# Denominators copied between two exponentials, three raw and swapped buffers, means in three bf16 parts, and one projected quarter behind the last run

**Profile.** One profiled execution on the slowest core, in us unless ns is written; L12 is line 12 of the kernel. 1 busy time (PEld: TensorE's weight loads), 2 busy tenths in 40 slices (PEclk: granted clock), 3 DMA queues, 4 the chain that ended last, 5 costly groups with the idle time before them and its releaser, 6 DMA issues.

```text
span 2200.5 us, 35562 instructions; the slowest of 8 cores (2178.2 to 2200.5 us)
## 1 busy us (share of the span) xinstructions
PE 1980.3 (90%) x11474; PEld 948.2 (43%) x11474; DVE 1304.9 (59%) x1753; ACT 901.5 (41%) x1255; POOL 30.4 (1%) x61
## 2 busy tenths in 40 slices
PE   3798898989898999886897789999999999999997
PEld 2544354445354455431233334444444444444443
DVE  5456566657666666641346646555477776664666
ACT  2354454545454555677571144444333232000004
POOL 0000000000000000001000000000000000000000
PEclk9899899999999999997998989999999999999999
DMA  8578788778888777749112089988699888434533
GB/s 228 146 184 212 205 228 228 227 211 240 231 241 222 228 212 216 231 149 173 41 39 96 20 301 340 347 305 306 212 339 353 306 305 288 172 135 134 186 140 153
DMA packets 108144, 469.27 MB, mean 213 GB/s; under 512 B 13504, under 2 KB 30656, under 8 KB 75072
## 3 DMA queue, kind: packets, MB, share of 16 engines
q1 hardware_dynamic: 99616, 432.82, 59.8%
q0 software_dynamic: 8208, 34.08, 9.3%
q10 hardware_dynamic: 144, 0.11, 0.0%
HBM read 480.46 MB, written 8.39 MB: 222 GB/s over the span
## 4 chain that ended last, share of the span: by engine, by line
PE 72%; DMA 13%; DVE 6%; issue 4%; ACT 3%; SPq 1%; DVEq 0%; ACTq 0%; POOL 0%; POOLq 0%
PE pS L825 18%; PE pU L678 10%; PE pS L866 6%; PE pU L687 6%; DMA STG<-x_rest 5%; PE pAV L825 4%; PE pDN L825 4%; DMA STG<-w_t 4%; PE pU L713 4%; PE pAV L777 4%; PE pU L866 3%; PE pS L754 3%; PE pU L697 3%; PE pDN L784 2%; PE pAV L866 2%
## 5 line engine op out<-in xcount | busy, mean ns | idle before, releaser
L825 PE MATMUL pS<-X,WT 128*128 128x512 bf16 x1888 | 414.5, 380 | 2.2 <-ACT X L1257 1.3
L1047 DVE TENSOR_SCALAR WT<-FS,ST 128x2048 bf16<-128x2048 f32 x130 | 167.2, 1286 | 231.5 <-DMA FS<-w_t 90.5
L1300 ACT ACTIVATE EX<-pS,CF 128x1024 bf16<-128x1024 f32 (+1 forms) x320 | 297.6, 988 | 13.1 <-PE pS L754 12.7
L678 PE MATMUL pU<-XL,WQK 128*128 128x512 bf16 x1232 | 290.3, 390 | 2.1 <-ACT XL L1195 2.1
L825 PEld LDWEIGHTS pS<-X,WT 128*128 128x128 bf16 x1888 | 185.0, 98 | 226.1 <-issue 5.3
L1334 ACT ACTIVATE JK<-FS 128x2048 bf16<-128x2048 f32 x88 | 168.2, 1911 | 271.2 <-DMA FS<-w_t 268.9
L678 PEld LDWEIGHTS pU<-XL,WQK 128*128 128x128 bf16 x1232 | 119.6, 100 | 152.0 <-issue 30.2
L687 PE MATMUL pU<-WV,XL 128*128 128x256 bf16 x1536 | 182.4, 279 | 1.7 <-ACT RAW L1215 1.7
L1050 DVE TENSOR_TENSOR WT<-WT,LQ 128x2048 bf16<-128x2048 bf16 x132 | 161.8, 1225 | 14.1 <-DVE LQ L1048 0.5
L1048 DVE TENSOR_SCALAR LQ<-FS,ST 128x2048 bf16<-128x2048 f32 x130 | 166.4, 1280 | 0.0
L687 PEld LDWEIGHTS pU<-WV,XL 128*128 128x128 bf16 x1536 | 151.8, 100 | 32.9 <-issue 10.9
(11 more groups left out here) (141 smaller groups left out, 2028.4 us busy)
## 6 DMA issues: line engine op xcount, KB each, us to landing
FS<-w_t SPq DMA_DIRECT2D x218, 1024.0 KB, 7.8
STG<-x_rest SPq DMA_DIRECT2D x104, 512.0 KB, 6.6
STG<-x_rest_t SPq DMA_DIRECT2D x104, 512.0 KB, 5.8
STG<-w_t SPq DMA_DIRECT2D x88, 512.0 KB, 7.1
XI<-x_loc SPq DMA_DIRECT2D x12, 1024.0 KB, 11.0
ROT<-RAW SPq DMA_DIRECT2D x160, 64.0 KB, 3.3
WV<-wv_t POOLq DMA_DIRECT2D x8, 1024.0 KB, 12.8
WQK<-wq_t POOLq DMA_DIRECT2D x16, 512.0 KB, 9.5
```

Of the source, the lines that this page charges most:

```text
L678: ins = t.matmul(dst[:, :], w[:, dc * 128:(dc + 1) * 128], xl(dc, c0, c0 + 512), start=(dc == 0), stop=(dc == 15))
L825: ins = t.matmul(FB[n % 6], wtile(i)[:, dc * 128:(dc + 1) * 128], x2(dc, th), start=(dc == 0), stop=(dc == 15))
L1047: sig(v.tensor_scalar(WT[i % 4][:, :], src, RG(m), 0.5, ALU.mult, ALU.is_gt), v_own)
L1300: sig(s.activation(ex3(st)[:, :, c0:512], pS[k][:, :].rearrange("p (h q) -> p h q", h=2)[:, :, c0:512], AF.Exp, bias=BL(kt) if a < 15 else ...
```

**Old kernel.**

- time, median of 3 (lowest to highest): 2208.63 us (2203.95 to 2402.36)
- the profiled execution: 2202.11 us, span of its slowest core 2200.5 us
- spans of the 8 cores: 2178.2 to 2200.5 us
- TensorE (PE) busy: 1980.3 us, 90%
- VectorE (DVE) busy: 1304.9 us, 59%
- ScalarE (ACT) busy: 901.5 us, 41%
- mean granted TensorE clock, slowest core: 0.955
- HBM read: 480.46 MB, 222 GB/s over the span with the writes

**Task.**

```python
def layernorm(x): return (x - mean(x)) / sqrt(var(x) + 1e-5)

# x: (8192, 2048) f32; 32 heads of 64; heads 0..29 local, 30 and 31 global
def attention(x, Wq, Wk, Wv, Wo, bo):
    q, k, v = heads(x @ Wq.T), heads(x @ Wk.T), heads(x @ Wv.T)
    q, k = rope(q), rope(k)                # x*cos + rotate_half(x)*sin
    # local: blocks of 1024 queries, keys from 512 before the block, causal
    # global: all keys up to the query, causal
    out = softmax(q @ k.T / 8 + mask) @ v
    return out @ Wo.T + bo

def ternary(w): return clip(round(w / (mean(abs(w)) + 1e-8)), -1, 1)
def ffn(x, w1, w2, w3):                    # w1, w2: (5632, 2048), w3: (2048, 5632)
    return (sigmoid(x @ ternary(w1).T) * (x @ ternary(w2).T)) @ ternary(w3).T

x = x + layernorm(attention(layernorm(x), ...))
x = x + layernorm(ffn(layernorm(x), ...))
```

**Patch.** Denominators: ScalarE copies pDN to RCP in f32 between the two exponentials of the next block, VectorE splits RCP into DH and DL afterwards, and TensorE's next run waits for the copies of values and denominators only. Raw and swapped buffers are three each. The mean of a chunk is split into three bf16 parts by four VectorE operations and broadcast by six bf16 products; means (MB) and foreign rotary tables (GT) have one buffer each, and the mean stands one chunk ahead in the plan. The first four projected tiles are spread at 8 slots each, their last quarter (3, 3) behind the last run. For the last four, the scaling by the inverse deviation moves to ScalarE. The first weight loads wait for later row tiles, the feed-forward loads have another order, and three of their first four are issued earlier.

```diff
-        put(stat_slot(xs, k) + 2, "m", (k,))
+        put(xs[k - 1][0] if k else stat_slot(xs, k) + 2, "m", (k,))
...
             if tc < 4:
-                put(G1 + 2 + 7 * tc + (0, 2, 4, 5)[hs], "o", (tc, hs), 2)
+                if (tc, hs) == (3, 3):
+                    put(NB + 1, "o", (tc, hs))
+                else:
+                    put(G1 + 2 + 8 * tc + 2 * hs, "o", (tc, hs), 2)
...
-        e = G1 + 2 + 7 * tc + 6 if tc < 4 else NB + 3 + 4 * (tc - 4) + 3
+        e = G1 + 2 + 8 * tc + 7 if tc < 3 else NB + 1 if tc == 3 else NB + 3 + 4 * (tc - 4) + 3
...
+        rawb = lambda j, W: RAW2[:, 0:W] if j % 3 == 2 else RAW[:, (j % 3) * 512:(j % 3) * 512 + W]
+        rotb = lambda j, W: ROT2[:, 0:W] if j % 3 == 2 else ROT[:, (j % 3) * 512:(j % 3) * 512 + W]
...
         for j in range(NF):
-            if j >= 2:
-                FORD.append(("q", 0, j))
+            if j + 2 < NF:
+                FORD.append(("q", 0, j + 2))
             FORD.append(("a", 1, j))
...
-        fs = lambda i: FS[:, (i % 4) * 2048:(i % 4) * 2048 + 2048]
+        fs = lambda i: FS[:, ((i + 2) % 4) * 2048:((i + 2) % 4 + 1) * 2048]
...
 # SyncE: swap
-                if j >= 2:
-                    y.wait_ge(v_rp, j - 1)
+                if j >= 3:
+                    y.wait_ge(v_rp, j - 2)
...
+                for c in range(NCH):
+                    if b == (XS[c - 1][1] + 4 if c else 0):
+                        if c:
+                            y.wait_ge(v_rp, ROPE_N[USER[("x", c - 1)]] + 1)
+                        y.dma_start(GT[:, :], d_tr.ap()[c]).then_inc(l_gt, 16)
...
 # SyncE, behind the last run
+            fstage(0)
             for tc in range(5, 8):
...
-            y.wait_ge(v_r1, 8)
+            y.wait_ge(v_r1, 7)
+            fstage(2)
+            fstage(3)
             y.wait_ge(v_x2, 8)
             y.wait_ge(a_u, EV_N[USER[("w", 7, 1)]])
...
+            y.wait_ge(v_u, EV_N[USER[("o", 7, 3)]])
+            fstage(1)
+            for i in range(4, len(FORD)):
+                y.wait_ge(*f_free(i - 4))
+                fstage(i)
...
 # GpSimd, start
-            g.wait_ge(l_x[0], 16)
+            g.wait_ge(l_x[1], 16)
             vload(0)
+            g.wait_ge(l_x[2], 16)
             wload(WORD[0])
+            g.wait_ge(l_x[3], 16)
             wload(WORD[1])
-            g.wait_ge(v_xn, 8)
+            g.wait_ge(v_xn, 11)
...
 # TensorE
-                    t.wait_ge(v_av, u[1] + 1)
+                    t.wait_ge(v_dl, u[1] + 1)
...
                     for k in range(2):
-                        ins = t.matmul(dst[:, k * 128:(k + 1) * 128],
-                                       MV(c)[:, 2 * k:2 * k + 1].to_broadcast([128, 128]), IDF,
-                                       start=True, stop=True)
+                        t.matmul(dst[:, k * 128:(k + 1) * 128],
+                                       MP(c, k, 0), IDE, start=True, stop=False)
+                        t.matmul(dst[:, k * 128:(k + 1) * 128], MP(c, k, 1), IDE,
+                                 start=False, stop=False)
+                        ins = t.matmul(dst[:, k * 128:(k + 1) * 128], MP(c, k, 2), IDE,
+                                       start=False, stop=True)
...
                 if first and r:
                     t.wait_ge(v_av, r)
+                    t.wait_ge(a_dh, r)
...
 # VectorE: item, after the statistics of a chunk
+                        mean = MV(c).rearrange("p (t m) -> p m t", t=2)[:, 0, :]
+                        own()
+                        sig(v.tensor_copy(MPC(c, 0), mean), v_own)
+                        own()
+                        sig(v.tensor_tensor(MRE(0), mean, MPC(c, 0), ALU.subtract), v_own)
+                        own()
+                        sig(v.tensor_copy(MPC(c, 1), MRE(0)), v_own)
+                        own()
+                        sig(v.tensor_tensor(MPC(c, 2), MRE(0), MPC(c, 1), ALU.subtract), v_mp)
...
 # VectorE: residual
-                sig(v.tensor_scalar(ap[:, :], ap[:, :], FV(0)[:, 0:1], FRS(0), ALU.subtract, ALU.mult),
-                    v_own)
                 v.wait_ge(l_xr, 16 * (tc + 1))
-                own()
+                if tc < 4:
+                    sig(v.tensor_scalar(ap[:, :], ap[:, :], FV(0)[:, 0:1], FRS(0), ALU.subtract,
+                                        ALU.mult), v_own)
+                    own()
...
-                    sig(v.tensor_copy(AVC[:, :], pAV[:, :]), v_own)
+                    sig(v.tensor_copy(AVC[:, :], pAV[:, :]), v_av)
                     v.wait_ge(a_dh, r + 1)
-                    sig(v.tensor_tensor(DL[:, :], pDN[:, :], DH[:, :], ALU.subtract), v_av)
+                    sig(v.tensor_copy(DH[:, :], RCP[:, :]), v_own)
+                    own()
+                    sig(v.tensor_tensor(DL[:, :], RCP[:, :], DH[:, :], ALU.subtract), v_dl)
...
 # ScalarE
                 elif u[0] == "m":
                     c = u[1]
-                    if c >= 2:
-                        s.wait_ge(v_it, ITEM_N[("d", c - 2, 3)] + 1)
+                    if c >= 1:
+                        s.wait_ge(v_it, ITEM_N[("d", c - 1, 3)] + 1)
...
+            def denominators(b):
+                if 1 <= b <= NB and BLOCKS[b - 1][5]:
+                    r = BLOCKS[b - 1][0]
+                    s.wait_ge(t_av, b)
+                    if r:
+                        s.wait_ge(v_at, r)
+                    sig(s.activation(RCP[:, :], pDN[:, :], AF.Copy), a_dh)
...
+                        if k == 1:
+                            denominators(b)
                         sc = 1.0
...
-                if 1 <= b <= NB and BLOCKS[b - 1][5]:
-                    r = BLOCKS[b - 1][0]
-                    s.wait_ge(t_av, b)
-                    if r:
-                        s.wait_ge(t_u, USER[("bc", r - 1)] + 1)
-                    sig(s.activation(DH[:, :], pDN[:, :], AF.Copy), a_dh)
...
+                        if tc >= 4:
+                            own()
+                            sig(s.activation(ST[:, 234:235], ST[:, 233:234], AF.Copy, scale=FRS(0)),
+                                a_own)
+                            own()
+                            sig(s.activation(ap[:, :], ap[:, :], AF.Identity, bias=ST[:, 234:235],
+                                             scale=FRS(0)), a_o)
```

More of the change, by code:

```diff
@@ L297, in build_nc @@
         SL = at("SL", T0 + 31744, 1536, BF16)
-        GT = at("GT", T0 + 34816, 1024, BF16)
+        GT = at("GT", T0 + 34816, 512, BF16)
+        RAW2 = at("RAW2", T0 + 35840, 512, BF16)
         AVC = at("AVC", T0 + 36864, 512, F32)
@@ L303, in build_nc @@
         VT = at("VT", T0 + 43008, 512, BF16)
-        MB = at("MB", T0 + 44032, 512, F32)
+        MB = at("MB", T0 + 44032, 256, F32)
+        ROT2 = at("ROT2", T0 + 45056, 512, BF16)
         CB = at("CB", T0 + 46080, 416, BF16)
@@ L328, in build_nc @@
         BG = lambda kt: CF[:, 12 + kt:13 + kt]
-        IDF = CF[:, 76:204]
+        MPB = ST[:, 236:248].bitcast(BF16)
+        MPC = lambda c, j: MPB[:, (c % 2) * 6 + 2 * j:(c % 2) * 6 + 2 * j + 2]
+        MP = lambda c, k, j: MPB[:, (c % 2) * 6 + 2 * j + k:(c % 2) * 6 + 2 * j + k + 1
+                                 ].to_broadcast([128, 128])
+        MRE = lambda j: ST[:, 248 + 2 * j:250 + 2 * j]
         ONEF = ST[:, 232:233].to_broadcast([128, 128])
@@ L389, in build_nc @@
         l_stg = [sem("l_stg%d" % i) for i in range(4)]
-        l_rot = [sem("l_rot0"), sem("l_rot1")]
-        l_gt = [sem("l_gt0"), sem("l_gt1")]
+        l_rot = [sem("l_rot0"), sem("l_rot1"), sem("l_rot2")]
+        l_gt = sem("l_gt")
         l_wo = sem("l_wo")
@@ L426, in build_nc @@
         v_it = sem("v_it")
+        v_mp = sem("v_mp")
         v_st = sem("v_st")
@@ L431, in build_nc @@
         v_av = sem("v_av")
+        v_dl = sem("v_dl")
         v_at = sem("v_at")
@@ L522, in swap @@
                 W = 256 if USERS[n][0] == "x" else 512
-                raw = RAW[:, (j % 2) * 512:(j % 2) * 512 + W]
-                rot = ROT[:, (j % 2) * 512:(j % 2) * 512 + W]
+                raw = rawb(j, W)
+                rot = rotb(j, W)
                 y.wait_ge(a_u, EV_N[n])
-                if j >= 2:
-                    y.wait_ge(v_rp, j - 1)
-                y.dma_start(rot[0:128:2, :], raw[1:128:2, :]).then_inc(l_rot[j % 2], 16)
-                y.dma_start(rot[1:128:2, :], raw[0:128:2, :]).then_inc(l_rot[j % 2], 16)
+                if j >= 3:
+                    y.wait_ge(v_rp, j - 2)
+                y.dma_start(rot[0:128:2, :], raw[1:128:2, :]).then_inc(l_rot[j % 3], 16)
+                y.dma_start(rot[1:128:2, :], raw[0:128:2, :]).then_inc(l_rot[j % 3], 16)
             def stage(i):
@@ L541, in stage @@
                     src = d_xt.ap()[c, :, q * 1024:(q + 1) * 1024]
-                    if q == 0:
-                        if c >= 2:
-                            y.wait_ge(v_rp, ROPE_N[USER[("x", c - 2)]] + 1)
-                        o = (c % 2) * 512
-                        y.dma_start(GT[:, o:o + 512], d_tr.ap()[c]).then_inc(l_gt[c % 2], 16)
```

(59 more changed lines are left out.)

**Effect.** Change in run time: -1.0%.

| | before | after |
|---|---|---|
| median, beside each other on one chip | 2208.0 us | 2183.94 us (2182.76 to 2187.24) |
| ratio to the kernel before, 95% interval | | 0.9899 (0.988 to 0.9919) |
| TensorE / VectorE / ScalarE busy, slowest core | 1980.3 / 1304.9 / 901.5 us | 1960.8 / 1331.5 / 907.0 us |

What follows compares the result with a forecast made beforehand. The prediction took TensorE, busy for 90% of the span, to bound the kernel, so only shorter waits count. Its terms summed to 38 - 6 = 32 us off about 2204 us, giving 2172 us, range 2142 to 2200 us.

Steps and rivals of the forecast that it cites:

- the side (within 2%): Whole kernel: time within 2% of before, chance 0.64, against 0.33 for faster by over 2% and 0.03 for slower.
- The hand-over: Run's start in attention: value product needs only the AVC copy and ScalarE's denominators, about 0.65 us in 14 waits, some 9 us.
- a third pair mostly lets the queue wait less: Late staging before a run: third raw and swapped buffers leave the transfer rate unchanged and mostly shorten queue waits, 3 us.
- Losses on VectorE: In 26 chunks: four more small VectorE operations and a later mean, plus single buffers for means and tables, 6 us lost.
- the product of the means: Broadcast of each chunk's mean on TensorE: about as long in three parts as before, no gain or loss counted.
- The strongest rival: One mean buffer holds each chunk's first subtraction for ScalarE's eviction, 3 us in 26 chunks, near 2255 us; slower: chance 0.03.
- The moved quarter: End of the attention: a projected quarter moved there fills the 7.3 us before the last broadcast, 6 us saved.
- ScalarE's scaling: Last four projections: scaling on ScalarE takes 1.3 us per tile off VectorE, where TensorE waited 13.8 us for evictions, 5 us saved.
- Feed-forward loads: Up-projection: weight tiles fetched ahead remove the 8.6 us wait before the third up-projected tile, 8 us saved.
- Start and clock: Weight loads held back at the start save 2 us; fewer gaps lift the granted clock where it is 0.86, 5 us.

**Why the prediction was right in its range and off in its terms.**

The forecast was 2172 us (2142 to 2200), with 32 us off; measured were 2183.94 us and 22 us off. The range and the side (within 2%) held. The sum did not hold term by term: terms that were too small and terms that were too large offset each other, so that the total came as near as it did is partly luck. The main cause of the 1.0% is the hand-over at the end of a run of attention. Put back alone, it took the kernel to 2202.34 us, a ratio of 1.0002 to the kernel before, against 0.9899.

**The hand-over (forecast 9 us; measured about 20 us when removed).** At a run's end VectorE copies the values out of PSUM (AVC) and makes DL, the low part of the denominators. The mechanism was named rightly: VectorE, late from its staged tiles, copied AVC and then made DL 0.60 us later, and TensorE waited for DL. The term was mis-sized. It counted 0.65 us in each of 14 waits. In the local runs TensorE stood idle before the first value product of a run for 47.2 us before, 32.8 us after, and 49.6 us in the kernel with only the old hand-over put back (means of the eight cores): 14 to 17 us, not 9. From the end of a run's last denominator product to the next run's first value product it was 5.79 us before, 5.40 us after and 5.91 us with the old hand-over put back (means over 27 hand-overs on each of eight cores). Two things were not counted. In 54 of 216 hand-overs before, DL started over 1 us after AVC, up to 2.18 us, because VectorE then also stood waiting for ScalarE's copy. And more hand-overs than 14 had a wait: 15 to 18 of a core before, and 22 to 26 with the old hand-over put back.

Against this, waits for VectorE's causal mask rose from 7.1 to 14.8 us, so all of TensorE's waits in the local runs fell by 9.1 us, from 71.7 to 62.6. The rest of the stretch's 16.5 us is TensorE's speed: its busy time fell from 708.5 to 701.7 us for nearly the same products, at a granted clock of 0.962 in place of 0.953 (full is 2.4 GHz, the other level 1.2 GHz). With the old hand-over put back it was 706.4 us at 0.953. So the removed waits seem to pay twice, once as waits and once in the clock; that the one causes the other was not tested by itself.

**Why three buffers matter (forecast 3 us; measured 7 to 12 us).** With two raw and two swapped buffers in the changed kernel, its time went from 2183.94 to 2193.03 us, the ratio from 0.9899 to 0.9952 (12 us), and the mean span of the cores from 2170.3 to 2177.0 us. The step that failed is "a third pair mostly lets the queue wait less". SyncE's queue was not the point. In the kernel before, ScalarE could not evict a projection until VectorE's rotary product had freed one of two raw buffers, and everything behind it in ScalarE's queue waited too:

```profile
230.53 0.60 ACT L1215 ACTIVATE RAW<-pU 128x512 bf16<-128x512 f32 x1 [7.26 <-DVE QB L940]
```

Such waits for the rotary product (QB) summed to 43.6 us in the local runs of the slowest core before, and to 1.9 us after. With the old hand-over their removal did not show in the times: two or three buffers gave 1.0006 and 1.0002. With the new one, two buffers cost 0.5%. It is not that the next run then waits for ScalarE's copy of the denominators: with two buffers as with three this copy had ended at least 1.59 us before the next run's first value product, at each of the 27 hand-overs of every core. With two buffers TensorE's projections waited 5.0 us for ScalarE to evict an earlier one, against 0.2 us with three, and 3.5 us more stood before the first value products, mostly released by VectorE's copy still. The two account for the 7.9 us by which TensorE's waits in the local runs grew, from 62.6 to 70.5 us. The Trainium skill's page "PSUM — Partial Sum Buffer", section "Engine vs sequencer instructions", says that ScalarE's and VectorE's queues are strict FIFO. By that rule what stands behind a blocked eviction waits with it, and the trace agrees: with two buffers an eviction that had waited 3.18 us for QB started at 230.58 us, and the exponentials behind it at 231.07.

**Losses on VectorE (forecast 6 us lost; no net loss seen).** The four small operations per chunk, the earlier mean and the single buffers were to cost 6 us. VectorE's busy time did rise by 27 us. Of the three, only the four operations were taken out again by a run, which put the means back to f32: it was not faster (2194.86 us against 2183.94), and TensorE's waits in its local runs were 61.2 us against 62.6. Inside that sum two differences offset each other: with f32 means the mask waits were 7.2 us against 14.8, and the waits before a run's first value product 39.6 us against 32.8. So the longer mask waits may be the forecast loss, but nothing is left of it in the sum. The forecast also took the product of the means to be about as long in three parts; it was shorter, 0.35 us against 0.55. The strongest rival, 3 us in each of 26 chunks and 2255 us (26 times 3 us on top of 2172 would be 2250), did not come.

**The moved quarter and ScalarE's scaling (forecast 6 and 5 us; 6 us together).** The end of the attention became 8.0 us shorter and the stretch behind it 2.0 us longer, though a quarter of the output projection moved into it. Most of the quarter is done while TensorE would have stood waiting. On the slowest core the time from the last value product's start to the first product of the fifth projected tile was 11.1 us before (1162.48 to 1173.55) and 12.0 us after (1141.14 to 1153.10), though the quarter, some 5 us, now lies in it. The scaling on ScalarE gained nothing visible: waits on evictions went only from 13.8 to 11.7 us, and those on the second norm's XN rose from 3.9 to 7.0 us. ScalarE takes 2.09 us for a pass that took VectorE 1.33, and VectorE now waits for it instead of computing. The pass before (first row) and after (second row):

```profile
1236.93 1.33 DVE L1009 TENSOR_SCALAR APR<-APR,ST 128x2048 f32<-128x2048 f32 x1
...
1235.29 2.09 ACT L1372 ACTIVATE APR<-APR,ST 128x2048 f32<-128x2048 f32 x1
```

VectorE's waits from 1160 to 1260 us in the kernel after:

```profile
DVE ATT L1052 <- ACT APR L1372: 4.4, 3, 2.6
DVE XN L1065 <- ACT ST L1427: 0.9, 1, 0.9
```

The two were not run apart, so how they share the 6 us is open.

**Feed-forward loads (forecast 8 us; measured 0).** This step failed outright. The wait of 8.6 us on the third weight tile was taken away as forecast, and turned into a wait on the sigmoid. In both kernels ScalarE's queue has the absolute sums of the first four w2 tiles ahead of the first sigmoid, and these loads were still late. The timeline of ScalarE and TensorE after:

```profile
1254.99 1.91 ACT L1389 ACTIVATE JK<-FS 128x2048 bf16<-128x2048 f32 x1 [7.28 <-DMA FS<-w_t]
...
1269.36 1.91 ACT L1389 ACTIVATE JK<-FS 128x2048 bf16<-128x2048 f32 x1 [4.52 <-DMA FS<-w_t]
...
1271.38 1.28 ACT L1381 ACT_TABLE_LOAD   x1
1272.68 1.08 ACT L1381 ACTIVATE HID<-pS 128x512 bf16<-128x512 f32 x2
...
1273.42 1.86 PE L852 MATMUL pS<-X,WT 128*128 128x512 bf16 x4 [8.70 <-ACT HID L1381]
```

The fourth sum had ended by 1271.4, a table load of 1.28 us and the sigmoid followed, and the products went on at 1273.42. The earlier loads had not brought the first sigmoid forward: it came 39.7 us after the first up-projected product, and 39.8 us with the loads put back (means of the eight cores). With the loads put back the kernel took 2181.71 us, ratio 0.9896, as with them.

**Start and clock (forecast 2 and 5 us; neither shown).** The start was 1.8 us shorter, but between the profiled executions of seven kernels with the same loads and norms there it varied by 2.9 us. The clock did rise behind the attention, as forecast: from 0.86 to 0.90 between 1200 and 1250 us, and from 0.845 to 0.895 in the stretch between the last value product and the first up-projection (mean of the cores). That stretch did not get shorter; with the moved quarter TensorE was busy in it for 72.2 us instead of 68.3. In the local runs, where no clock term had been set, the clock rose from 0.953 to 0.962.

**What to carry to other kernels.**

Let the next stage wait for the copies that free its accumulators, and for nothing that is computed from them. Before counting a removed wait as won, look at what the next consumer in the same stretch waits for: here a load moved ahead for one engine left TensorE 8.7 us in front of another. Price a late hand-over from the idle time in front of the next run, in two kernels, not by the length of the instruction that is taken out. And where two events end within 0.1 us of each other, do not trust the name in a list of waits: compare the delay with that of clear cases, here 0.47 us from VectorE's copy to the product.

**What the runs showed of the hardware.**

The same stretch of local runs had a granted clock of 0.951 with TensorE waits of 81.0 us, 0.953 with 77.0 and with 71.7 us, 0.957 with 70.5 us, 0.962 with 62.6 us and 0.963 with 60.7 us (means of eight cores): small differences in waiting came with about 1% of granted clock. In the changed kernel the first value product of a run that waited for VectorE's copy started 0.46 to 0.56 us after its end (55 cases). A chunk's mean, broadcast by six bf16 products of 128x128, took TensorE 0.35 us from first start to the next product's start, and by two f32 products (four recorded passes) 0.55 us (medians of 174 and 183 cases without a wait inside, on eight cores): three bf16 parts were a third shorter. A pass of a 128x2048 f32 tile took ScalarE 2.09 us and VectorE 1.33 us.
